# Eight-core attention and feed-forward kernel: context tiles loaded ahead of row tiles, a chain shifted by one unit, a longer warm-up

## The chip, the cores and the metric

The kernel runs on all 8 cores of one Trainium2 chip. Every core executes the same program on its own 128 of the 1,024 query rows. The metric is device time in microseconds of the slowest core; smaller is better.

## What is computed

Two layers, each a cross-attention followed by a feed-forward part, all with residual additions (reference, cut to what matters):

```
x = x + fake_quant(layernorm(x)) @ fake_quant(ctx)          # layer 0 attention: a product with quantised context rows
x = x + base(layernorm(x)) + lora_experts(layernorm(x))     # layer 0 feed-forward, router with 8 experts, top 2
x = x + attention(layernorm(x), ctx; 32 heads, 8 kv heads, rms-normed q and k) @ Wo
x = x + gated_low_rank(layernorm(x))                        # layer 1 feed-forward, 64 experts, top 16
```

`ctx` is 1,024 rows of 1,024 numbers per batch. The second layer needs the keys and values of the whole context, and these don't depend on `x`. The first layer needs the context quantised.

## The kernel before

**Units.** The projections of the second layer are cut into units of 24 matmuls of 128x512 (8 chunks of the inner dimension, three passes each, since every float32 operand is split into a high and a low float16 part). Units 0 to 15 are values: `("V", b, t)`, half `b` of the columns, context tile `t`. Then come 16 key units `("K", b, t)` with 8 query units `("Q", g, 0)` between them, at places that the table `AFTER_K` gives. A unit's result lies in one of 3 PSUM banks (`UNIT_BANKS`), so TensorE starts unit `u` only when VectorE has read unit `u - 3` (`unit_used`). For the first eight units it also needs both parts of context tile `t` (`ct_lo`), and the first unit of a weight block needs each quarter of the block (`w_lo`).

**Splitting.** An operand arrives by DMA as float32. ScalarE writes its high part (`ctx_high` L454, `high` L450), VectorE the low part (`ctx_low` L632, `low` L627). Turned context tiles (`ctx_t`, in the row text `v_mem<-in_ctx_t`) go through a ring of 3 buffers (`RING_T`), row tiles (`ctx_kn`) through another ring of 3 (`RING_N`), weights in quarters of 512 KB through a ring of 5 (`RING_W`, `stage<-in_wblk`). A ring buffer is loaded again only when VectorE is done with it.

**The first layer between the units.** Quantising a row tile takes `ctx_linear` (ScalarE L462), `ctx_round`, `ctx_shift` and a sum (VectorE L638, L643, L650). The layer norm of `x` is `stats` (L654 to L661) and `normalise` (the Newton steps L133 to L142 and L670), whose end is `h_done`. ScalarE and VectorE quantise `h` (L511, L747, L516). The later steps hang on numbers of units: `C1_TURN`, `PRODUCT` (the product with the quantised context), `H2_TURN` (turning the normed rows, L996), `LOW` (router and first half of the base weights), `BASE1`, `LORA` (expert product, after which VectorE adds into `xa`, L783, and takes statistics) and `H3_TURN`.

**What sets the order.** Each engine works through its instructions strictly in the order of the code; nothing is reordered by a scheduler. For every unit `u`, ScalarE and VectorE run `unit(u)` (reading the bank: L488 and L698 for a value unit, L497 and L704 to L708 for a key or query unit), then `between(u)`, then the quarters of weights that `SPLIT_AFTER[u]` lists. SyncE issues all DMAs, also in order, so a wait on a ring holds back all loads behind it. Before the units TensorE runs `WARM_UP` matmuls of ones (L989).

```
                    if u + CTX_EARLY < KT:
                        ctx_low(u + CTX_EARLY)
                    if u < KT:
                        ctx_round(u)
                        ctx_shift(u)
```

Of the kernel before, what the change touches and what calls it, by code (L numbers as in the profile page):

```python
# [20 lines left out]
KT = KV // P  # L21
# [11 lines left out]
PIECES = 4  # L33
# [17 lines left out]

UNITS = [("V", b, t) for b in range(2) for t in range(KT)]
LATE = 3
AFTER_K = {1: 0, 3: 1, 5: 2, 7: 3, 9: 4, 10: 5, 11: 6, 15: 7}
for n in range(2 * KT):
    UNITS += [("K", n // KT, n % KT)] + ([("Q", AFTER_K[n], 0)] if n in AFTER_K else [])
NU = len(UNITS)
NORMED = [u for u in range(NU) if UNITS[u][0] != "V"]
UNIT_BANKS = 3
STARTS = 2  # L60
WARM_UP, WARM_NORM = 9, 12
LAST_UNIT = {(k, b): u for u, (k, b, _) in enumerate(UNITS)}


# [6 lines left out]
for n, (name, _, _) in enumerate(ITEMS):  # L71
# [2 lines left out]
RING_W = 5  # L74
RING_T = 3
RING_N = 3
CTX_EARLY = 5


SPLIT_AFTER = {1: (4,), 3: (5,), 4: (6,), 5: (7,), 6: (8, 9), 7: (10, 11), 8: (12, 13), 9: (14,), 10: (15, 16), 11: (17,),  # L80
# [3 lines left out]

SPLIT_WITH = {0: (56, 57)}
for g in range(NG):
    for c in range(PIECES):
        t = (3, 3, 4, 5)[c] if g == 0 else HG * g + c + max(3 - g, 0)
# [18 lines left out]
ONE_TURN = 18  # L107


C1_TURN, PRODUCT, H2_TURN, LOW, BASE1, LORA, H3_TURN = 5, 9, 11, 12, 13, 14, 16  # L110


class Links:
# [31 lines left out]
def build(nc, x, ctx_kn, ctx_t, mask, quant, wblk, wra, lora_b, bias, normw, wqr, keys_t, out):  # L145
    with ExitStack() as mem:
# [215 lines left out]
        with nc.Block() as block:  # L362

            @block.sync
            def _(sp):
                def load_w(q):
                    item, c = SPLITS[q]
                    name, blk, _ = ITEMS[item]
                    if q >= RING_W:
                        lo_wait(sp, q - RING_W)  # L370
                    if name == "S":
                        src = wra if c == 0 else lora_b
                    else:
                        src = wblk[blk, :, c * PIECE:(c + 1) * PIECE]
                    sp.dma_start(staged(q), src).then_inc(w_in[q % RING_W], 16)

                def load_ctx_t(t):
                    if t >= RING_T:
                        sp.wait_ge(ct_lo, t - RING_T + 1)
                    sp.dma_start(ct_f[t % RING_T], ctx_t[t, :, :]).then_inc(ct_in[t % RING_T], 16)  # L380

                def load_ctx(j):
                    if j >= RING_N:
                        sp.wait_ge(c2_done, j - RING_N + 1)
                    sp.dma_start(ctx_f[j % RING_N], ctx_kn[j, :, :]).then_inc(cn_in[j % RING_N], 16)

                for n in range(STARTS):
                    for half in range(2):
                        cols = start_columns(half)
                        sp.dma_start(ct_f[n][:, cols], ctx_t[n, :, cols]).then_inc(ct_start[n][half], 16)  # L390
                        first = n * PIECE + half * PIECE // 2
                        sp.dma_start(staged(n)[:, cols], wblk[ITEMS[0][1], :, first:first + PIECE // 2])\
                            .then_inc(w_start[n][half], 16)
                for n in range(STARTS, PIECES):
                    if n < RING_T:
                        load_ctx_t(n)
                    load_w(n)
                sp.dma_start(qp[:, :], quant).then_inc(const_in, 16)
                sp.dma_start(nw[:, :], normw).then_inc(const_in, 16)
                sp.dma_start(xa[:, :], x).then_inc(x_in, 16)  # L400
                for n in range(KT - RING_T):
                    load_ctx_t(RING_T + n)
                    if n < RING_N:
                        load_ctx(n)
                    if n:
                        load_w(PIECES + n - 1)
                for n in range(RING_N, 6):
                    load_ctx(n)
                sp.dma_start(biast, bias).then_inc(bias_in, 16)
                load_w(8)  # L410
                load_ctx(6)
                load_w(9)
                load_ctx(7)
                for q in range(10, len(SPLITS)):
                    load_w(q)
                    if q == FIRST["K1"]:
                        sp.dma_start(maskt[:, :], mask).then_inc(mask_in, 16)
                        sp.dma_start(wq[:, :], wqr).then_inc(router_in, 16)
                        sp.dma_start(keys[:, :], keys_t).then_inc(router_in, 16)
                for n in range(2):  # L420
                    sp.wait_ge(y_added, n + 1)
                    sp.dma_start(out[:, n * W512:(n + 1) * W512], x_half(n)).then_inc(out_sent, 16)
                sp.wait_ge(out_sent, 32)
# [20 lines left out]
            def _(act):  # L444
# [12 lines left out]
                def ctx_linear(j):  # L457

                    if j == 0:
                        act.wait_ge(qc_done, 2)  # L460
                    act.wait_ge(cn_in[j % RING_N], 16 * (j // RING_N + 1))
                    nc.scalar.activation(ctx_f[j % RING_N], ctx_f[j % RING_N], ACT.Relu, scale=qc[:, 1:2],  # L462
                                         bias=qp[:, 3:4]).then_inc(c_lin, 1)
# [39 lines left out]
                def between(u):  # L503

                    if u + CTX_EARLY < KT:
                        ctx_high(u + CTX_EARLY)
                    if u < KT:
                        ctx_linear(u)
                    if u == 1:
                        act.wait_ge(h_done, 1)  # L510
                        nc.scalar.activation(h[:, :], h[:, :], ACT.Relu, scale=qc[:, 0:1], bias=qp[:, 1:2])\  # L511
# [110 lines left out]
            def _(dve):  # L622
# [7 lines left out]
                def ctx_low(t):  # L630
                    dve.wait_ge(ct_hi, t + 1)
                    nc.vector.tensor_tensor(ctx_tile(1, t), ct_f[t % RING_T],  # L632
                                            ctx_tile(0, t), ALU.subtract)\
                        .then_inc(ct_lo, 1)

                def ctx_round(j):
                    dve.wait_ge(c_lin, j + 1)
                    nc.vector.tensor_scalar(ctx_f[j % RING_N], ctx_f[j % RING_N], QMAX, RND, ALU.min, ALU.add)\  # L638
                        .then_inc(c_round, 1)
# [28 lines left out]
                def normalise():  # L668
                    rsqrt(nc, link, st[:, 14:15], st[:, 15:16], st[:, 16:17])
                    nc.vector.tensor_scalar(h[:, :], xa[:, :], st[:, 12:13], st[:, 15:16], ALU.subtract, ALU.mult)\  # L670
                        .then_inc(h_done, 1)
# [64 lines left out]
                def between(u):  # L736

                    if u == 0:
                        normalise()
                    if u + CTX_EARLY < KT:  # L740
                        ctx_low(u + CTX_EARLY)
                    if u < KT:
                        ctx_round(u)
                        ctx_shift(u)
                    if u == 2:
                        dve.wait_ge(x_lin, 1)
                        nc.vector.tensor_scalar(h[:, :], h[:, :], QMAX, RND, ALU.min, ALU.add).then_inc(x_round, 1)  # L747
# [112 lines left out]
                        .then_inc(share_used, 1)  # L860


                ctx_low(RING_T)
                dve.wait_ge(x_in, 16)
                stats()
                for t in range(RING_T + 1, CTX_EARLY):
                    ctx_low(t)
                for u in range(NU - LATE):
                    unit(u)
# [445 lines left out]
```

## Time and profile before

| | |
|---|---|
| time before, median of 3 runs | 465.06 us |
| lowest and highest of the 3 runs | 438.26 and 486.94 us |
| span of the profiled execution, slowest core (core 2) | 436.3 us |
| spans of the 8 cores in it | 432.9 to 436.3 us |

The profiled execution is given by its span, from the first to the last instruction. The run whose time fits it is the lowest, 438.26 us: 2.0 us lie around the span. Times inside the profile count from the start of the span; PE is TensorE's matmuls, DVE is VectorE, ACT is ScalarE, SPq the queue from which SyncE issues DMAs.

### The profile page before, as it was taken

To read this page: it belongs to the slowest core of one execution; us is meant where nothing else is said; L and a number is where in the kernel's file an instruction comes from. 1 tells how busy PE (TensorE), PEld (TensorE's weight loads), DVE (VectorE), ACT (ScalarE), POOL (GpSimd) and SP (SyncE) were. 2 spreads that over 40 slices of the span, in tenths; PEclk is the share of its full clock that TensorE was granted. 3 is DMA by queue.
4 is the path that set the end of the run, shared out by engine and by line. 5 is a ranking of instruction groups with operands and counts; after the bars stand their busy time and mean duration, and the time that the engine had idled before them with its cause. 6 is when DMAs were issued, how large, how long until landed. Compare 5 with 4: busy or idle time off the path is not lost.

```text
span 436.3 us, 6071 instructions; the slowest of 8 cores (432.9 to 436.3 us)
## 1 busy us (share of the span) xinstructions
PE 417.1 (96%) x2163; PEld 216.9 (50%) x2164; DVE 356.3 (82%) x771; ACT 272.9 (63%) x533; POOL 7.8 (2%) x13
## 2 busy tenths in 40 slices
PE   4996999999999999999999999999999999999886
PEld 1442444454455445555554555554555555557363
DVE  2668799952599979799986989999998999888962
ACT  3428783402356644666637859888988888797610
POOL 1000000000000000000000000000000000000410
PEclk8899999999999999999999999999999999999969
DMA  7998587642187755487760342436453433345501
GB/s 162 329 284 284 178 259 202 137 144 55 47 189 194 186 159 142 112 189 177 189 159 2 98 96 80 113 98 153 127 154 98 124 118 96 109 127 153 145 2 48
DMA packets 18206, 62.36 MB, mean 143 GB/s; under 512 B 2304, under 2 KB 2432, under 8 KB 18176
## 3 DMA queue, kind: packets, MB, share of 16 engines
q1 hardware_dynamic: 18176, 61.98, 53.2%
q8 instruction: 17, 0.28, 0.3%
q14 instruction: 13, 0.11, 0.1%
HBM read 61.45 MB, written 0.52 MB: 142 GB/s over the span
## 4 chain that ended last, share of the span: by engine, by line
PE 80%; DVE 9%; DMA 7%; issue 1%; ACT 1%; SPq 0%; DVEq 0%; ACTq 0%
PE psum L1023 40%; PE psum L982 14%; PE psum L1100 9%; PE psum L1129 7%; PE psum L1115 6%; DMA v_mem<-in_ctx_t 5%; PE psum L1034 2%; DMA stage<-in_wblk 2%; PE psum L1142 1%; DVE w_mem L627 1%; DVE h L927 1%; DVE c_mem L900 1%; DVE c_mem L632 1%; DVE w_mem L834 1%; PE psum L1054 1%
## 5 line engine op out<-in xcount | busy, mean ns | idle before, releaser
L1023 PE MATMUL psum<-w_mem,c_mem 128*128 128x512 f16 x768 | 172.6, 383 | 9.1 <-DVE w_mem L807 4.9
L1023 PEld LDWEIGHTS psum<-w_mem,c_mem 128*128 128x128 f16 x768 | 75.2, 98 | 99.7 <-issue 7.5
L627 DVE SCALAR_TENSOR_TENSOR w_mem<-stage,w_mem 128x1024 f16<-128x1024 f32 x86 | 102.6, 1218 | 3.1 <-ACT w_mem L450 2.5
L450 ACT ACTIVATE w_mem<-stage 128x1024 f16<-128x1024 f32 x86 | 88.7, 1068 | 8.7 <-DMA stage<-in_wblk 8.7
L497 ACT ACTIVATE junk<-psum 128x128 bf16<-128x128 f32 x96 | 25.3, 281 | 50.1 <-PE psum L1023 50.1
L591 ACT ACTIVATE c_mem<-psum 128x512 f16<-128x512 f32 x64 | 34.7, 596 | 21.4 <-PE psum L1115 21.3
L1100 PE MATMUL psum<-k_mem,q_mem 128*128 128x512 f16 x192 | 46.7, 379 | 0.4 <-DVE stat L834 0.3
L834 DVE CUSTOM_DVE_ANT_0 w_mem<-psum,maskt 128x1024 f32<-128x1024 f32 x32 | 39.0, 1219 | 8.0 <-PE psum L1100 4.5
L982 PE MATMUL psum<-w_mem,h_mem 128*128 128x512 f16 x192 | 43.9, 379 | 1.5 <-DVE h_mem L852 0.7
L1023 PE MATMUL psum<-w_mem,ht 128*128 128x512 f16 x192 | 42.9, 379 | 0.0
L900 DVE TENSOR_TENSOR c_mem<-psum,c_mem 128x512 f16<-128x512 f32 x64 | 41.0, 682 | 1.0 <-ACT c_mem L591 0.9
L536 ACT ACTIVATE w_mem<-w_mem,stat 128x1024 f32<-128x1024 f32 x32 | 36.9, 1154 | 3.7 <-DVE stat L834 3.7
L1129 PE MATMUL psum<-c_mem,v_mem 128*128 128x512 f16 x168 | 38.5, 379 | 0.0
L1115 PE MATMUL psum<-ident,w_mem 128*128 128x128 f32 x256 | 33.2, 273 | 0.0
L1115 PEld LDWEIGHTS psum<-ident,w_mem 128*128 128x128 f32 x256 | 30.0, 140 | 6.2
L488 ACT ACTIVATE v_mem<-psum 128x512 f16<-128x512 f32 x16 | 9.4, 589 | 32.8 <-PE psum L1023 32.8
L1100 PEld LDWEIGHTS psum<-k_mem,q_mem 128*128 128x128 f16 x192 | 18.6, 98 | 21.7 <-DVE stat L834 0.6
L1023 PEld LDWEIGHTS psum<-w_mem,ht 128*128 128x128 f16 x192 | 18.8, 98 | 21.1
L982 PEld LDWEIGHTS psum<-w_mem,h_mem 128*128 128x128 f16 x192 | 18.6, 98 | 21.4 <-issue 2.4
L549 ACT ACTIVATE w_mem<-w_mem,stat 128x1024 f32<-128x1024 f32 x25 | 28.7, 1149 | 0.0
L698 DVE SCALAR_TENSOR_TENSOR v_mem<-psum,v_mem 128x512 f16<-128x512 f32 x16 | 11.0, 686 | 18.3 <-ACT v_mem L488 18.3
L1129 PEld LDWEIGHTS psum<-c_mem,v_mem 128*128 128x128 f16 x168 | 16.4, 98 | 16.7
(156 smaller groups left out, 390.6 us busy)
## 6 DMA issues: line engine op xcount, KB each, us to landing
stage<-in_wblk SPq DMA_DIRECT2D x94, 512.0 KB, 5.1
k_mem<-in_ctx_kn SPq DMA_DIRECT2D x8, 512.0 KB, 5.8
v_mem<-in_ctx_t SPq DMA_DIRECT2D x6, 512.0 KB, 11.9
v_mem<-in_ctx_t SPq DMA_DIRECT2D x4, 256.0 KB, 7.7
stage<-in_wblk SPq DMA_DIRECT2D x4, 256.0 KB, 8.1
stage<-in_wra SPq DMA_DIRECT2D x1, 544.0 KB, 6.8
xa<-in_x SPq DMA_DIRECT2D x1, 512.0 KB, 10.5
q_mem<-in_bias SPq DMA_DIRECT2D x1, 512.0 KB, 5.9
```

The lines of the kernel that those rows point to most:

```text
L450: nc.scalar.activation(parts(q, 0), staged(q), ACT.Copy, scale=WSC).then_inc(w_hi, 1)
L536: nc.scalar.activation(prob[r], prob[r], ACT.Exp, bias=stat[:, 0, r:r + 1], scale=-1.0, accum_out=stat[:, 1, r:r + 1]).then_inc(exped, 1)
L549: nc.scalar.activation(prob[r], prob[r], ACT.Copy, scale=stat[:, 2, r:r + 1]).then_inc(normed[0], 1)
L591: nc.scalar.activation(pt[g % 2][0][:, 4 * c:4 * c + 4, i * P:(i + 1) * P], turn_bank[c].rearrange("p (k n) -> p k n", k=4), ACT.Copy).the ...
L627: nc.vector.scalar_tensor_tensor(parts(q, 1), staged(q), WSC, parts(q, 0), ALU.mult, ALU.subtract)\
L834: nc.vector.tensor_tensor_reduce(out=prob[r].rearrange("p (n w) -> p n w", n=2), in0=psum[:, score_bank(t):score_bank(t) + 2, :], in1=mask ...
L900: nc.vector.tensor_tensor(part[1], turn_bank[c].rearrange("p (k n) -> p k n", k=4), part[0], ALU.subtract).then_inc(p_lo, 1)
L982: ins = nc.tensor.matmul(dst, left[k][l], right[k][r], start=(first and k == 0 and (l, r) == PASSES[0]), stop=(last and k == n - 1 and (l, ...
L1023: ins = nc.tensor.matmul(bank[u % UNIT_BANKS], left, w[r][:, k, :], start=(k == 0 and (l, r) == PASSES[0]), stop=(k == KC - 1 and (l, r) = ...
L1100: ins = nc.tensor.matmul(bank[score_bank(t) + n], qt[l][:, t, :], kt[r][:, g, n * W512:(n + 1) * W512], start=((l, r) == PASSES[0]), stop= ...
L1115: ins = nc.tensor.transpose(turn_bank[c][:, j * P:(j + 1) * P], prob[t % RING_E][:, k * P:(k + 1) * P], ident[:, :])
L1129: ins = nc.tensor.matmul(value_bank(g), v[l][:, g // HG, k, g % HG * P:(g % HG + 1) * P], pt[g % 2][r][:, k, :], start=(k == 0 and (l, r) ...
```

## The change

- SyncE issues turned context tiles 3 and 4 ahead of the transfer of `x`. Behind `x` the order is tile 5, row tile 0, tile 6, row tile 1, tile 7, then weight quarters 4 to 7 alternating with row tiles 2 to 5.
- Row tile `j` is quantised after unit `j + 2` instead of after unit `j` (the last two both after unit 8, `ROWS_AFTER`).
- `CTX_EARLY` is 4 instead of 5: the turned tile split between two units is tile `u + 4`.
- VectorE takes the statistics of `x` after reading unit 0, directly ahead of `normalise`; before, they stood ahead of unit 0.
- The second block of value weights (quarters 4 to 7) is split after units 3, 4, 5, 6 instead of 1, 3, 4, 5, and later quarters move with it up to quarter 33 (`SPLIT_AFTER`).
- `PRODUCT` to `H3_TURN` are one unit later, `C1_TURN` stays. The first query unit comes after key unit 2, not 1.
- `WARM_UP` is 20 instead of 9.

```diff
-AFTER_K = {1: 0, 3: 1, 5: 2, 7: 3, 9: 4, 10: 5, 11: 6, 15: 7}
+AFTER_K = {2: 0, 3: 1, 5: 2, 7: 3, 9: 4, 10: 5, 11: 6, 15: 7}
-WARM_UP, WARM_NORM = 9, 12
+WARM_UP, WARM_NORM = 20, 12
-CTX_EARLY = 5
+CTX_EARLY = 4
+ROWS_AFTER = {2: (0,), 3: (1,), 4: (2,), 5: (3,), 6: (4,), 7: (5,), 8: (6, 7)}
-SPLIT_AFTER = {1: (4,), 3: (5,), 4: (6,), 5: (7,), 6: (8, 9), 7: (10, 11), 8: (12, 13), 9: (14,), 10: (15, 16), 11: (17,),
-               13: (18, 19), 14: (20, 21), 15: (22, 23), 16: (24, 25), 17: (26, 27), 18: (28, 29), 19: (30, 31),
+SPLIT_AFTER = {3: (4,), 4: (5,), 5: (6,), 6: (7,), 7: (8,), 8: (9,), 9: (10, 11), 10: (12, 13), 11: (14, 15), 12: (16, 17),
+               14: (18, 19, 20), 15: (21, 22), 16: (23, 24), 17: (25, 26), 18: (27, 28), 19: (29, 30), 20: (31, 32), 21: (33,), 22: (34, 35), 23: (36, 37), 25: (38, 39), 26: (40, 41), 27: (42, 43), 28: (44, 45),
-C1_TURN, PRODUCT, H2_TURN, LOW, BASE1, LORA, H3_TURN = 5, 9, 11, 12, 13, 14, 16
+C1_TURN, PRODUCT, H2_TURN, LOW, BASE1, LORA, H3_TURN = 5, 10, 12, 13, 14, 15, 17
+                load_ctx_t(RING_T)
+                load_ctx_t(RING_T + 1)
                 sp.dma_start(xa[:, :], x).then_inc(x_in, 16)
-                for n in range(KT - RING_T):
-                    load_ctx_t(RING_T + n)
-                    if n < RING_N:
+                for n in range(3):
+                    load_ctx_t(RING_T + 2 + n)
+                    if n < 2:
                         load_ctx(n)
-                    if n:
-                        load_w(PIECES + n - 1)
-                for n in range(RING_N, 6):
-                    load_ctx(n)
-                sp.dma_start(biast, bias).then_inc(bias_in, 16)
+                for n in range(PIECES):
+                    load_w(PIECES + n)
+                    load_ctx(n + 2)
...
-                    if u < KT:
-                        ctx_linear(u)
+                    for j in ROWS_AFTER.get(u, ()):
+                        ctx_linear(j)
...
                     if u == 0:
+                        dve.wait_ge(x_in, 16)
+                        stats()
                         normalise()
...
-                ctx_low(RING_T)
-                dve.wait_ge(x_in, 16)
-                stats()
-                for t in range(RING_T + 1, CTX_EARLY):
+                for t in range(RING_T, CTX_EARLY):
                     ctx_low(t)
```

The order on VectorE around units 0 to 2, before. Its rows are turned tile 3 (L632), statistics of `x`, tile 4, the reading of unit 0 (L698), normalise to L670, tile 5, row tile 0 (L638, L643), the reading of unit 1.

```order
L632 TENSOR_TENSOR c_mem<-v_mem,c_mem 128x1024
L654 BN_STATS st<-xa 128x6 x2
...
L632 TENSOR_TENSOR c_mem<-v_mem,c_mem 128x1024
L698 SCALAR_TENSOR_TENSOR v_mem<-psum,v_mem 128x512
...
L670 TENSOR_SCALAR h<-xa,st 128x1024
L632 TENSOR_TENSOR c_mem<-v_mem,c_mem 128x1024
L638 TENSOR_SCALAR k_mem<-k_mem 128x1024
L643 TENSOR_SCALAR k_mem<-k_mem 128x1024
L698 SCALAR_TENSOR_TENSOR v_mem<-psum,v_mem 128x512
```

And in the changed kernel (its line numbers are 1 to 3 higher: L633 is the context split, L699 the reading of a value unit):

```order
L633 TENSOR_TENSOR c_mem<-v_mem,c_mem 128x1024
L699 SCALAR_TENSOR_TENSOR v_mem<-psum,v_mem 128x512
L655 BN_STATS st<-xa 128x6 x2
...
L671 TENSOR_SCALAR h<-xa,st 128x1024
L633 TENSOR_TENSOR c_mem<-v_mem,c_mem 128x1024
L699 SCALAR_TENSOR_TENSOR v_mem<-psum,v_mem 128x512
L633 TENSOR_TENSOR c_mem<-v_mem,c_mem 128x1024
L699 SCALAR_TENSOR_TENSOR v_mem<-psum,v_mem 128x512
L633 TENSOR_TENSOR c_mem<-v_mem,c_mem 128x1024
L639 TENSOR_SCALAR k_mem<-k_mem 128x1024
```

The statistics stand behind the reading of unit 0, tile 4 behind normalise, and units 1 and 2 are read ahead of the first row tile.

The order on VectorE around the expert product, before: the adds into `xa` (L783), statistics, two quarters, the reading of value unit 15 (L698), normalise to L670, two quarters, then the first key unit (L704 and on).

```order
L698 SCALAR_TENSOR_TENSOR v_mem<-psum,v_mem 128x512
L783 SCALAR_TENSOR_TENSOR xa<-psum,xa 128x512 x2
L654 BN_STATS st<-xa 128x6 x2
...
L627 SCALAR_TENSOR_TENSOR w_mem<-stage,w_mem 128x1024 x2
L698 SCALAR_TENSOR_TENSOR v_mem<-psum,v_mem 128x512
L133 TENSOR_SCALAR st<-st 128x1
...
L670 TENSOR_SCALAR h<-xa,st 128x1024
L627 SCALAR_TENSOR_TENSOR w_mem<-stage,w_mem 128x1024 x2
L704 TENSOR_SCALAR ss<-ss 128x4
```

And in the changed kernel:

```order
L628 SCALAR_TENSOR_TENSOR w_mem<-stage,w_mem 128x1024 x3
L699 SCALAR_TENSOR_TENSOR v_mem<-psum,v_mem 128x512
L786 SCALAR_TENSOR_TENSOR xa<-psum,xa 128x512 x2
L655 BN_STATS st<-xa 128x6 x2
...
L628 SCALAR_TENSOR_TENSOR w_mem<-stage,w_mem 128x1024 x2
L705 TENSOR_SCALAR ss<-ss 128x4
...
L709 TENSOR_TENSOR h_mem<-psum,ss 128x512
...
L671 TENSOR_SCALAR h<-xa,st 128x1024
L628 SCALAR_TENSOR_TENSOR w_mem<-stage,w_mem 128x1024 x2
```

The unit read between the adds and normalise was a value unit (one instruction) and is now the first key unit (twelve instructions, L705 to L709).

On TensorE, around the same place, before:

```order
L982 MATMUL psum<-q_mem,hgt 128x512 x6
L1023 MATMUL psum<-w_mem,c_mem 128x512 x48
L996 MATMUL psum<-ident,h 128x128 x8
L1023 MATMUL psum<-w_mem,c_mem 128x512 x24
L1034 MATMUL psum<-ident,h_mem 128x128 x4
```

And in the changed kernel:

```order
L982 MATMUL psum<-q_mem,hgt 128x512 x6
L1023 MATMUL psum<-w_mem,c_mem 128x512 x48
L1034 MATMUL psum<-ident,h_mem 128x128 x4
L996 MATMUL psum<-ident,h 128x128 x8
L1023 MATMUL psum<-w_mem,c_mem 128x512 x24
```

Two units still lie between the expert product (L982) and the turning of `h` (L996), now with the turning of the first key unit (L1034) ahead of it; but the two are key units 16 and 17, where they were units 15 and 16.

## Rows read from the trace of the kernel before

**Rows 1.** Page, part 1: busy us (share of the span) and instructions by engine

```profile
PE 417.1 (96%) x2163; PEld 216.9 (50%) x2164; DVE 356.3 (82%) x771; ACT 272.9 (63%) x533; POOL 7.8 (2%) x13
```

**Rows 2.** Windows, TensorE of core 2: stretch, PE busy (matmuls), granted clock, DMA share, GB/s

```profile
0.00:49.00 49.00, 38.65 (x161) 0.93 0.82 244
49.00:260.00 211.00, 210.91 (x1056) 1.00 0.59 149
```

**Rows 3.** Timeline, TensorE of core 2: start, us, what [idle before <-releaser]

```profile
1.28 3.89 PE L989 MATMUL psum<-ones 128*128 128x512 f16 x9 [1.28 <-POOL off L431]
9.76 1.44 PE L1023 MATMUL psum<-w_mem,c_mem 128*128 128x512 f16 x3 [4.59 <-DVE w_mem L807]
28.61 5.34 PE L1023 MATMUL psum<-w_mem,c_mem 128*128 128x512 f16 x24 [0.28 <-DVE v_mem L698]
36.70 5.34 PE L1023 MATMUL psum<-w_mem,c_mem 128*128 128x512 f16 x24 [2.75 <-DVE v_mem L698]
49.04 20.88 PE L1023 MATMUL psum<-w_mem,c_mem 128*128 128x512 f16 x96 [0.55 <-DVE v_mem L698]
```

**Rows 4.** Timeline, VectorE of core 2, units 0 to 3

```profile
18.44 2.58 DVE L627 SCALAR_TENSOR_TENSOR w_mem<-stage,w_mem 128x1024 f16<-128x1024 f32 x2 [2.24 <-ACT w_mem L450]
22.90 1.23 DVE L632 TENSOR_TENSOR c_mem<-v_mem,c_mem 128x1024 f16<-128x1024 f32 x1 [0.36 <-ACT c_mem L454]
33.39 1.23 DVE L632 TENSOR_TENSOR c_mem<-v_mem,c_mem 128x1024 f16<-128x1024 f32 x1 [2.27 <-ACT c_mem L454]
35.87 0.68 DVE L698 SCALAR_TENSOR_TENSOR v_mem<-psum,v_mem 128x512 f16<-128x512 f32 x1
48.20 0.69 DVE L698 SCALAR_TENSOR_TENSOR v_mem<-psum,v_mem 128x512 f16<-128x512 f32 x1 [1.85 <-ACT v_mem L488]
```

**Rows 5.** Timeline, ScalarE of core 2: high parts of turned tiles 3 and 5

```profile
21.75 1.06 ACT L454 ACTIVATE c_mem<-v_mem 128x1024 f16<-128x1024 f32 x1 [1.98 <-DMA v_mem<-in_ctx_t]
32.30 1.06 ACT L454 ACTIVATE c_mem<-v_mem 128x1024 f16<-128x1024 f32 x1 [5.28 <-DMA v_mem<-in_ctx_t]
```

**Rows 6.** Windows, TensorE of core 0, columns as in rows 2

```profile
7.00:8.00 1.00, 0.00 (x0) 0.68 1.00 234
```

**Rows 7.** Timeline, TensorE of core 0, its warm-up

```profile
1.28 3.41 PE L989 MATMUL psum<-ones 128*128 128x512 f16 x9 [1.28 <-POOL off L431]
```

**Rows 8.** Timeline, SyncE's queue of core 2: the transfer of x

```profile
9.54 0.45 SPq L400 DMA_DIRECT2D xa<-in_x  x1
```

**Rows 9.** DMA issues from 8 to 14 us: KB each, median us to landing

```profile
v_mem<-in_ctx_t SPq DMA_DIRECT2D x2, 512.0 KB, 11.7
xa<-in_x SPq DMA_DIRECT2D x1, 512.0 KB, 10.5
```

**Rows 10.** Timeline, VectorE of core 2: statistics and normalise, three times

```profile
24.05 1.28 DVE L654 BATCH_NORM_STATS2 st<-xa 128x6 f32<-128x512 f32 x2
28.39 0.14 DVE L133 TENSOR_SCALAR st<-st 128x1 int32<-128x1 int32 x1
30.31 0.81 DVE L670 TENSOR_SCALAR h<-xa,st 128x1024 f32<-128x1024 f32 x1
113.85 1.29 DVE L783 SCALAR_TENSOR_TENSOR xa<-psum,xa 128x512 f32<-128x512 f32 x2
117.03 2.36 DVE L627 SCALAR_TENSOR_TENSOR w_mem<-stage,w_mem 128x1024 f16<-128x1024 f32 x2
122.19 0.81 DVE L670 TENSOR_SCALAR h<-xa,st 128x1024 f32<-128x1024 f32 x1
125.38 0.17 DVE L704 TENSOR_SCALAR ss<-ss 128x4 f32<-128x4 f32 x1
127.56 0.69 DVE L708 TENSOR_TENSOR h_mem<-psum,ss 128x512 f32<-128x512 f32 x1
```

**Rows 11.** Timeline, TensorE of core 2: the two units behind the expert product, turning

```profile
113.65 10.52 PE L1023 MATMUL psum<-w_mem,c_mem 128*128 128x512 f16 x48
124.01 1.04 PE L996 MATMUL psum<-ident,h 128*128 128x128 f32 x8
```

More of the change, by code:

```diff
@@ L413, in _ @@
                 load_ctx(7)
+                sp.dma_start(biast, bias).then_inc(bias_in, 16)
                 for q in range(10, len(SPLITS)):
@@ L741, in between @@
                         ctx_low(u + CTX_EARLY)
-                    if u < KT:
-                        ctx_round(u)
-                        ctx_shift(u)
+                    for j in ROWS_AFTER.get(u, ()):
+                        ctx_round(j)
+                        ctx_shift(j)
                     if u == 2:
```

1 row of the table SPLIT_AFTER is left out of this document.

## The prediction

> **What bounds the kernel now.** First the busy shares: TensorE is busy for 417.1 of 436.3 us, so about 19 us can be had at all without removing work [rows 1]. Then the windows: in the first 49 us TensorE is busy for 38.65, so it stands for 10.35; in the 211 us behind them it is busy for 210.91, at full granted clock [rows 2]. The rest is in the tail, which the change doesn't touch. So whatever the change brings must come from the first 49 us, and it arrives at the end only if TensorE stays closed up behind them. The timeline shows where TensorE stands: 4.59 us between the warm-up and the first real matmul at 9.76, then 2.75 us ahead of unit 4 (start 36.70), and it reaches unit 6 at 49.04 [rows 3]. The releaser of unit 4 is the reading of unit 1's bank (L698 at 35.87, end 36.55), though unit 1 was long computed. VectorE is in order: ahead of that read stands the split of turned tile 5, which waited 2.27 us and began at 33.39, since ScalarE in turn waited 5.28 us for the tile's DMA, until 32.30 [rows 4, 5]. That DMA shared the queue with x, three row tiles and two weight quarters that nobody needed yet. The read of unit 3 at 48.20 waits in the same way behind work of the first layer, and releases unit 6 [rows 3, 4].
>
> **Durations used.** A unit is 24 matmuls, 5.18 us start to start (5.34 with its modelled end, or 20.88 for four) [rows 3]; a context or weight split takes 1.15 us of VectorE in a row of them (1.23 alone, 2.36 for two), a read of a value unit 0.6, both after subtracting the overlap of neighbours [rows 4, 10]. Statistics of x take 1.8 (an estimate from the 1.28 row and its small followers), normalise 2.7 (28.39 to 31.12) [rows 10]. Between VectorE's end and the matmul it releases lie 0.15 us (36.55 to 36.70).
>
> **Part 1, the warm-up.** The nine matmuls of core 2 take 3.89 us, 0.43 each; on core 0 they take 3.41, so some of them already ran at 0.216 [rows 3, 7]. The clock then fell to half during the eighth microsecond on core 0, some 3 us after its last warm-up matmul at 4.69 [rows 6, 7]. Twenty matmuls, nine at 0.43 and eleven at 0.216, end near 7.6, 2.2 us ahead of the first real one. If the clock is still full then, the first 36 matmuls cost less and units 0 to 2 are limited by the last two weight quarters instead (L627 ends at 19.7 and 21.0 [rows 4]): 19.8 plus six portions of 1.3 us is 27.6, against 28.33 before. Gain 0.7. Bounds: 0 if the clock falls anyway; if all twenty ran at 0.43 they would end at 9.9, a loss of 0.1. The Trainium skill (TensorE: Matmul & The Clock Gate, "What's actually happening") has the half clock as the default and activity as what lifts it; by that alone the 4.59 us gap costs a second cold start and the 2.2 us one may not. The fall on core 0 agrees with it; whether 2.2 us are short enough no row shows. I take 0.7, the nearest case.
>
> **Part 2, units 3 to 5.** The queue behind the fourth weight quarter (landed about 18.7) now holds tile 3, tile 4, x, tile 5, row tile 0, tile 6. x landed at 9.54 + 10.5 = 20.0, and tile 3 at 21.75 [rows 5, 8, 9], so a 512 KB transfer takes 1.5 us here, up to 2.3 in the slower stretch until 32.3 (three transfers behind tile 4). So tile 3 lands at 20.2, tile 4 at 21.8, x at 23.6 (23.2 to 25.6), tile 5 at 25.6, tile 6 by 30 to 32. VectorE does tile 3 from 22.5, reads unit 0 at 25.7 to 26.3, and then does statistics (28.1) and normalise (30.8): the wait for x that is added costs nothing, with 1 to 3 us in hand. Queued behind it are tile 4 (31.9), the read of unit 1 (32.5), tile 5 (33.6), the read of unit 2 (34.2). TensorE ends unit 3 at 32.8 and can go on with unit 4 at once (needs 31.9 and 32.5 + 0.15), with unit 5 at 38.0 too. So 2.75 and 0.67 us of waiting go. What is late next is thin: unit 4 has 0.15 us of slack. Each microsecond more on VectorE there costs a microsecond.
>
> **Part 3, units 6 to 10.** The row tiles come two units later, so the read of unit 3 stands only behind one row tile and the quantising of x: about 39.2 to 39.9, against 48.20 [rows 4]. Tile 7's load waits for tile 4's split at 31.9, lands near 37, and is split at 41.4; unit 7 needs it at 48.8. Unit 6 starts at 38.0 + 5.18 + 0.44 for the turning of the quantised rows = 43.6, against 49.04: **5.4 us gained** (part 1's 0.7 is in it). From there VectorE's work in a unit is a read 0.6, a row tile 2.1 and a quarter 1.15 = 3.85 us of 5.18, so it catches up. Its end of the fourth new value quarter (after unit 6) is 57.3, needed at 54.0 + 3.9 = 57.9: no stall, 0.6 in hand. All row tiles are done at 66.0, the product starts at 69.6. Normalise behind it ends at 83.9; the turning wants it at 83.9: a stall of 0.1.
>
> **Part 4, where the chain meets the keys.** Call the end of the expert product L (113.7 by this sum, with unit 15 done; before 113.65 with unit 15 still to come [rows 11]; the gain stands at 5.3). Before, VectorE did adds and statistics in 3.2 us (113.85 to 117.03), two quarters, a value unit, normalise to 123.0, and the turning began at 124.01: 1 us to spare [rows 10, 11]. Now three things are later:
> Quarter 21, the last of the first key block, is split after unit 15, behind the adds: L + 3.2 + 1.2 + 0.1 = L + 4.5. Unit 16 starts at L and wants it after 18 matmuls, L + 3.9. Stall 0.6 to 0.7.
> Between statistics and normalise stands unit 16, a key unit: it ends at L + 5.9, VectorE begins 1.2 us behind it (125.38 against 113.65 + 10.52 = 124.17) and takes 2.8 to 128.25 [rows 10]: L + 9.9. Normalise ends at L + 12.6. TensorE wants to turn after units 16 and 17 and one turning: 5.18 x 2 + 0.7 + 0.44 = L + 11.5. Stall 1.1 to 1.3.
> The low part of the turned rows then comes behind two quarters (2.3), the reading of unit 17 (2.8) and its low part (0.6): the first query unit is delayed by 0.4.
> Together with the 0.1 above, 2.5 us are given back. Bounds: 0.9 (if a stall in one place covers the next, and only the 1.1 less small change is paid), to 3.5 (each key unit with two quarters costs VectorE 2.8 + 0.6 + 2.3 = 5.7 us of 5.62, so a lag isn't recovered until the next unit without quarters).
>
> **The rest at nothing.** The 11 extra matmuls lie in the gap of 4.59; moved quarters 22 to 33 stand at least one unit ahead of their use; the bias transfer moves behind row tile 7 and is needed only at 84. SyncE's queue waits for row tiles at 37 to 57, and holds back quarters 5 to 9 behind them; they are taken from 47 on, 3 us or more after landing. If that cover went, value unit 8 at 54 would wait for them.
>
> **Sum.** 438.3 (the profiled execution: span 436.3 plus 2.0, the lowest of the runs; their median is 465.06 and 6% above it, and I forecast an execution like the profiled one) - 5.3 - 0 + 2.4 (what is given back without the 0.1, already in 5.3) = 435.4. Start gain between 2.7 (the waits of unit 4 alone) and 6.0, given back 0.9 to 3.5: 433.2 to 439.1.
>
> **Rivals.**
> A. The hand-over at the keys costs nothing or little, because the units around it are shorter of work than I add up: 438.3 - 5.3 + 0.5 = 433.5. For it: the 1 us of reserve before. Against: the key unit's 2.8 us demonstrably stand in between now.
> B. Slower than before. x lands too late: it is issued behind the ring wait of tile 4 and behind two more tiles. The chain decides from 26.3 us on, when VectorE reaches the wait; everything on VectorE stands behind it. Before, tile 5 landed only at 32.3 [rows 5]. If x came at 32.3, 6.0 us late, unit 6 would start at 49.5 and the 2.4 be paid too: 438.3 + 0.5 + 2.4 = 441.2. Against: only three transfers lie between the weights and x's end.
> C. The start moves but doesn't gain: another wait (tile 6 or 7, or quarters 4 to 7 behind row tiles) takes 3 us: 438.4, no change.
> D. The clock. The same page of the Trainium skill (the caution on the peak-current limiter, in "Wait — 56ns, not 53.3ns?") budgets 1.95 GHz for all cores at dense matmuls. Here 211 us at 99.9% busy were granted 1.00 [rows 2], so this execution doesn't bear it out. As a mechanism from rows: if a denser start made one of four such stretches run at 0.8, 210.91 / 4 x 0.25 = 13 us more, 448.
>
> **How the numbers follow.** Forecast 0.50, A 0.20, B 0.08, C 0.18, D 0.04. No case but D and an unforeseen gain leaves the 2% around 438.3 (8.8 us), about what a measurement of this kernel can tell from no change. Faster by more would need all 10 us of the start: 0.04. Slower by more: 0.05. Within: 0.91. The range 431.5 to 440.5 holds the forecast, A, C and half of B.
>
> **What would show it.** Right: warm-up matmuls end near 7.6 with the clock staying up; unit 4 behind unit 3 without a gap; unit 6 at 43 to 44.5; new idle time ahead of the last third of unit 16 and of the turning of h (L996) near 126, where TensorE had none; the span at about 433.5. Wrong: a wait of VectorE for x near 26 us, idle time ahead of unit 8, or no new idle time near 118 and 126.

## The result and the profile after

The changed kernel took 436.5 us in the median of six runs (lowest 436.07); its ratio to the kernel before is **0.9951, interval 0.9933 to 0.9970**: 2.1 us of 438.3 faster. The median of all runs of the kernel before, 451.59 us with the new ones, can't be set against it, since several of them were disturbed by a lower clock; the ratios here leave such runs out. Forecast were 435.4 us, so 2.9 us faster, in a range of 431.5 to 440.5.

The page of the changed kernel, part 1 (busy us, share, instructions):

```profile
PE 419.1 (97%) x2175; PEld 217.3 (50%) x2175; DVE 355.5 (82%) x771; ACT 272.8 (63%) x533; POOL 7.8 (2%) x13
```

The timeline of TensorE, slowest core (now core 0), the start. It answers to [rows 3]:

```profile
1.28 7.24 PE L989 MATMUL psum<-ones 128*128 128x512 f16 x20 [1.28 <-POOL off L432]
10.35 0.81 PE L1023 MATMUL psum<-w_mem,c_mem 128*128 128x512 f16 x3 [1.83 <-DVE w_mem L810]
...
20.32 23.62 PE L1023 MATMUL psum<-w_mem,c_mem 128*128 128x512 f16 x108 [0.73 <-DVE w_mem L628]
43.78 0.61 PE L1045 MATMUL psum<-ident_b,k_mem 128*128 128x128 bf16 x8
44.23 26.06 PE L1023 MATMUL psum<-w_mem,c_mem 128*128 128x512 f16 x120
```

Units 3 to 5 now run in one piece (the 108 matmuls begin within unit 1), and the first real matmuls take 0.27 us each with their modelled end where they took 0.48. There is no gap ahead of unit 4 or unit 6.

The first three real matmuls take 0.81 us on all eight cores, so at full clock. But between 11 and 18 us, while the first matmuls wait for parts of the weights and tiles, the granted clock fell on five cores (1, 3, 4, 5, 7) to 0.50 for 3 to 4 us. Windows of TensorE on core 1, then one of core 2, where it stayed up (columns as in [rows 2]):

```profile
11.00:14.00 3.00, 1.04 (x4) 0.99 1.02 389
14.00:17.00 3.00, 3.00 (x8) 0.50 0.94 290
```

```profile
14.00:17.00 3.00, 2.89 (x14) 1.00 0.94 270
```

In 3 us core 1 does 8 matmuls and core 2 does 14. The five cores start unit 6 at 44.5 in the mean, the three others at 43.6. Further on in the timeline of core 0 stand the new gaps, answering to [rows 11]:

```profile
112.87 1.46 PE L982 MATMUL psum<-q_mem,hgt 128*128 128x512 f16 x6
114.17 4.05 PE L1023 MATMUL psum<-w_mem,c_mem 128*128 128x512 f16 x18
118.84 6.65 PE L1023 MATMUL psum<-w_mem,c_mem 128*128 128x512 f16 x30 [0.62 <-DVE w_mem L628]
125.32 0.60 PE L1034 MATMUL psum<-ident,h_mem 128*128 128x128 f32 x4
127.10 1.09 PE L996 MATMUL psum<-ident,h 128*128 128x128 f32 x8 [1.17 <-DVE h L671]
128.03 5.34 PE L1023 MATMUL psum<-w_mem,c_mem 128*128 128x512 f16 x24
```

Unit 16 stops after 18 of its 24 matmuls for a weight quarter, and the turning of `h` waits for normalise. The gap that is printed is counted from a modelled end; start to start, unit 16 lost 118.84 - 114.17 - 18 x 0.216 = 0.8 us and the turning 127.10 - 125.32 - 0.44 = 1.3 us. VectorE in the same stretch, answering to [rows 10]:

```profile
114.37 1.29 DVE L786 SCALAR_TENSOR_TENSOR xa<-psum,xa 128x512 f32<-128x512 f32 x2
...
117.56 2.36 DVE L628 SCALAR_TENSOR_TENSOR w_mem<-stage,w_mem 128x1024 f16<-128x1024 f32 x2
121.52 0.17 DVE L705 TENSOR_SCALAR ss<-ss 128x4 f32<-128x4 f32 x1 [1.60 <-ACT junk L498]
...
123.69 0.69 DVE L709 TENSOR_TENSOR h_mem<-psum,ss 128x512 f32<-128x512 f32 x1
124.30 0.14 DVE L133 TENSOR_SCALAR st<-st 128x1 int32<-128x1 int32 x1
...
126.23 0.81 DVE L671 TENSOR_SCALAR h<-xa,st 128x1024 f32<-128x1024 f32 x1
```

VectorE idles for 1.60 us until the first key unit can be read, while the statistics for normalise have been ready since 117.5: only the order keeps it from working.

**The account over all cores.** One core says too little here, as the cores differ by up to 3.5 us in their start. The table has the start of four steps from each core's TensorE timeline, as the mean of the eight cores, and the mean span. In the changed kernel one unit (5.18) more lies ahead of the product, and one turning (0.44) more ahead of the turning of h.

| kernel | unit 6 | product (L1052) | expert product (L982) | turning of h (third) | span |
|---|---|---|---|---|---|
| before | 48.75 | 69.46 | 112.04 | 123.70 | 434.7 |
| changed | 44.18 | 70.08 | 112.82 | 127.04 | 432.6 |

At unit 6 the gain is 4.6 us (48.75 - 44.18). At the turning of h 123.70 + 5.18 + 0.44 - 127.04 = 2.3 are left: from the expert product to the turning the changed kernel takes 14.2 us where 11.66 + 0.44 = 12.1 would do. From there to the end both take the same, 311.0 against 305.6 + 5.6. The span gains 2.1. These are means of one profile of each kernel; three profiles of the changed kernel start unit 6 at 43.6 to 44.5, two of the kernel before at 48.7 and 48.9.

### The profile page after: what moved, and what is told of

It reads as the page before. It is cut to its first block, busy times and chain, and to the rows that moved or that the text cites. A ratio compares the mean times of both kernels' runs of the same rounds, so it can differ in the third digit from the quotient of the medians.

```text
span 434.3 us, 6093 instructions; the slowest of 8 cores (429.7 to 434.3 us)
## 1 busy us (share of the span) xinstructions
PE 419.1 (97%) x2175; PEld 217.3 (50%) x2175; DVE 355.5 (82%) x771; ACT 272.8 (63%) x533; POOL 7.8 (2%) x13
## 4 chain that ended last, share of the span: by engine, by line
PE 83%; DVE 10%; DMA 3%; issue 2%; SPq 1%; ACT 1%; DVEq 0%
PE psum L1023 42%; PE psum L982 13%; PE psum L1100 9%; PE psum L1129 7%; PE psum L1115 6%; DMA stage<-in_wblk 3%; DVE w_mem L628 2%; PE psum L1034 2%; PE psum L1142 1%; DVE h L927 1%; DVE c_mem L900 1%; DVE w_mem L837 1%; PE psum L1054 1%; PE psum L1210 1%; SPq L390 1%
## 5 line engine op out<-in xcount | busy, mean ns | idle before, releaser
L1023 PE MATMUL psum<-w_mem,c_mem 128*128 128x512 f16 x768 | 170.4, 379 | 4.0 <-DVE w_mem L810 2.2
L982 PE MATMUL psum<-w_mem,h_mem 128*128 128x512 f16 x192 | 43.9, 379 | 1.5 <-DVE h_mem L855 0.7
L982 PEld LDWEIGHTS psum<-w_mem,h_mem 128*128 128x128 f16 x192 | 18.5, 98 | 21.4 <-issue 2.4
L699 DVE SCALAR_TENSOR_TENSOR v_mem<-psum,v_mem 128x512 f16<-128x512 f32 x16 | 11.0, 687 | 18.5 <-ACT v_mem L489 18.5
L1129 PEld LDWEIGHTS psum<-c_mem,v_mem 128*128 128x128 f16 x168 | 16.4, 98 | 16.7
```

What stands on the lines that cost most here:

```text
L982: ins = nc.tensor.matmul(dst, left[k][l], right[k][r], start=(first and k == 0 and (l, r) == PASSES[0]), stop=(last and k == n - 1 and (l, ...
L1023: ins = nc.tensor.matmul(bank[u % UNIT_BANKS], left, w[r][:, k, :], start=(k == 0 and (l, r) == PASSES[0]), stop=(k == KC - 1 and (l, r) = ...
L1129: ins = nc.tensor.matmul(value_bank(g), v[l][:, g // HG, k, g % HG * P:(g % HG + 1) * P], pt[g % 2][r][:, k, :], start=(k == 0 and (l, r) ...
```

## Experiments

Fourteen runs in four series on three chips (the first two series on one chip), each timed beside the kernel before on the same chip. "Mean core" is the mean that the table above explains. The first theory was that of the prediction: the start gains by VectorE's freed queue, and VectorE's order at the keys gives half of it back. The rivals: the one-unit shift is harmless and the gaps only show a VectorE that is short of time; or the order of the loads is what gains.

**Closing the gaps at the keys.**

```diff
-               14: (18, 19, 20), 15: (21, 22), ...
+               14: (18, 19, 20, 21), 15: (22,), ...
...
                         link.wait()
                         stats()
-                    if u == LORA + 1:
                         normalise()
```

> The changed kernel with quarter 21 split after unit 14 instead of 15, and the third normalise directly behind its statistics, ahead of the first key unit. Theory (the start gains 4.6 us on the mean core, the hand-over at the keys gives 2.6 back as DVE order): the gaps of 0.62 before the last six matmuls of unit 16, of 1.17 before the turning of h and the 0.29 before the first query unit go, normalise ends at L + 5.9 instead of L + 12.6 (L: end of the expert product); the span is 2.0 to 2.5 us shorter than the changed kernel's, about 434.2 us, ratio to the kernel before 0.990. Rival (the gaps only show a deficit of VectorE, which is 90% busy there, and come back in the next key units): the gaps reappear within units 17 to 23 and the time stays within 0.5 us of the changed kernel.

Measured: 434.56 us, ratio **0.9872 (0.9857 to 0.9886)**. On the mean core unit 6 starts at 44.05, the turning of h at 124.78, 2.3 us ahead of the changed kernel, span 430.4. The run `e6_third` repeats it below. The timeline of TensorE on core 5 of `e6_third` has no gap left:

```profile
112.66 1.46 PE L981 MATMUL psum<-q_mem,hgt 128*128 128x512 f16 x6
113.95 10.52 PE L1022 MATMUL psum<-w_mem,c_mem 128*128 128x512 f16 x48
124.31 0.60 PE L1033 MATMUL psum<-ident,h_mem 128*128 128x128 f32 x4
124.75 1.04 PE L995 MATMUL psum<-ident,h 128*128 128x128 f32 x8
125.62 5.34 PE L1022 MATMUL psum<-w_mem,c_mem 128*128 128x512 f16 x24
```

And VectorE on the same core has the third normalise ahead of the key unit:

```profile
117.34 0.15 DVE L133 TENSOR_SCALAR st<-st 128x1 int32<-128x1 int32 x1
...
119.28 0.81 DVE L671 TENSOR_SCALAR h<-xa,st 128x1024 f32<-128x1024 f32 x1
120.01 1.22 DVE L628 SCALAR_TENSOR_TENSOR w_mem<-stage,w_mem 128x1024 f16<-128x1024 f32 x1
121.14 0.16 DVE L705 TENSOR_SCALAR ss<-ss 128x4 f32<-128x4 f32 x1
```

VectorE does the same work, and from 113 to 260 us no gap comes back on any core of either profile: it was order, not a lack of time.

**Only quarter 21 earlier** (the first of the two edits alone).

> The changed kernel with only quarter 21 split after unit 14 instead of 15. Theory: the gap in unit 16 (0.62, some 0.8 with the modelled end) goes, the gap before the turning of h stays at 1.1 to 1.2 since normalise hangs on the end of unit 16, which comes 0.8 earlier; time 0.7 us below the changed kernel. Rival (normalise is late for VectorE's whole backlog, not for unit 16): the second gap grows by what the first gives back and the time is that of the changed kernel.

Measured: 437.33 us, ratio 0.9939 (0.9924 to 0.9954). From the expert product to the turning of h 13.4 us (113.56 to 126.99) instead of 14.2: the 0.8 went as expected, and the printed gap ahead of the turning stayed at 1.18. The time, expected 0.7 us below the changed kernel, doesn't show it: unit 6 came 0.7 later in this profile (44.92), and the three profiles of the changed kernel itself differ by 1 us there.

**Only normalise earlier** (the second edit alone).

> The changed kernel with only the third normalise moved directly behind its statistics; quarter 21 stays behind it, split after unit 15. Theory: quarter 21 is then split at L + 3.2 + 2.7 + 1.2 = L + 7.2 and unit 16 waits for it from L + 3.9, a gap of some 3.3, while the gap before the turning of h goes; from the expert product to the turning of h some 14.2 to 14.5 us as in the changed kernel, time within 0.5 us of it. Rival (normalise alone is what is late): 1.3 us faster than the changed kernel.

Measured: ratio 1.0103 (1.0081 to 1.0126), on another chip than the first two series. On that chip the kernel with both edits has 1.0001 (`e6_again` below), so the missing first edit costs 1.0% there, 4.3 us on the mean core between the expert product and the turning (16.4 against 12.1). The gap of 3.3 is there. But 12.1 + 3.3 = 15.4 is already 1 us more than the 14.2 to 14.5 expected, a mistake in that sum, and the clock adds another. Core 0, TensorE's timeline and windows (columns as in [rows 2]):

```profile
118.94 4.05 PE L1022 MATMUL psum<-w_mem,c_mem 128*128 128x512 f16 x18
126.26 8.29 PE L1022 MATMUL psum<-w_mem,c_mem 128*128 128x512 f16 x30 [3.27 <-DVE w_mem L628]
```

```profile
124.00:126.00 2.00, 0.00 (x0) 1.00 0.01 4
126.00:128.00 2.00, 1.74 (x5) 0.55 0.39 88
128.00:130.00 2.00, 2.00 (x7) 0.60 0.82 246
```

Behind the gap the granted clock is 0.55 to 0.60, so mostly at the lower of its two levels (1.2 of 2.4 GHz), and the 30 matmuls take 8.29 us where they took 6.65 in the changed kernel. The wait costs itself and 1.6 us of slow matmuls. The gap is 3.3 us on all eight cores; on cores 0, 1, 3 and 6 the clock fell behind it, and the way takes 17.2 us, on the other four it stayed up, and the way takes 15.5. So quarter 21 pays its 0.8 alone, and the earlier normalise pays only behind it.

**The start alone**, with the chain, `AFTER_K` and the splits from unit 13 on as before.

```diff
-AFTER_K = {2: 0, ...}
+AFTER_K = {1: 0, ...}
-C1_TURN, PRODUCT, H2_TURN, LOW, BASE1, LORA, H3_TURN = 5, 10, 12, 13, 14, 15, 17
+C1_TURN, PRODUCT, H2_TURN, LOW, BASE1, LORA, H3_TURN = 5, 9, 11, 12, 13, 14, 16
```

> The changed kernel with the chain, AFTER_K and the splits from unit 13 on as in the kernel before: the start alone. Theory: row tile 7 is quantised at 66 to 66.7 on VectorE, unit 9 ends near 64.9 on the mean core, so the product waits 1.5 to 2 us; normalise behind it is late by 0 to 1; nothing is lost at the keys. Time 0 to 1 us below the changed kernel (435.5 to 436.5). Rival (the one-unit shift costs what it costs and the start alone would keep all 4.6): 434.

Measured: 436.88 us, ratio 0.9934 (0.9919 to 0.9949), as the changed kernel. The expected wait, core 6, TensorE's timeline:

```profile
67.57 0.38 PE L1052 MATMUL psum<-h_mem,ones 128*128 128x512 f16 x1 [1.57 <-DVE k_mem L644]
```

The time is a little above the 435.5 to 436.5 expected. On the mean core the way from unit 6 to the product is 22.45 us against 20.71 before, 1.7 lost; from the expert product to the turning it is 11.65 as before. So the shift by one unit avoids 1.7 us at the product and, in the order in which it was made, costs 2.3 behind it.

**The warm-up taken back to 9**, and **20 warm-up matmuls in the kernel before** (one number each).

> The changed kernel with 9 warm-up matmuls instead of 20. Theory of the prediction: the granted clock falls to half before the first real matmul and stays there for some 5 us, unit 2 ends 0.7 us later, and since VectorE's chain (unit 0, x, normalise, tile 4) hangs on unit 0's end, unit 6 and the end come 0.7 us later. Rival 1: the weight quarters limit the start at either clock: no difference. Rival 2: more, 1.5 us or above, if the half clock lasts past unit 0.

> The kernel before with 20 warm-up matmuls. Theory: units 0 to 2 end 0.7 us sooner but unit 4 waits for the read of unit 1 behind turned tile 5, which hangs on a DMA, so nothing or 0.3 us reaches unit 6 and the end (48.5 to 48.8 on the mean core). Rival (a cold clock at the start costs its matmuls wherever they stand): 0.7 to 1 us faster.

Measured: with 9 in the changed kernel 438.07 us, ratio 0.9946 (0.9930 to 0.9963); unit 6 at 45.38, 35.7 us behind the first real matmul (9.70), where the changed kernel takes 34.6 (9.56 to 44.18): about 1 us later, 0.7 were expected. In eight other profiles (three of the changed kernel, `e6_norm_ahead`, `e6_third`, `e5_quarter21`, `e7_start_alone` and `e4_x_first`), which share 20 warm-up matmuls and this start, the way takes 34.3 to 35.1, so the difference is 0.6 to 1.4. The ratio doesn't show it: the changed kernel has 0.9949 on the same chip. With 20 in the kernel before: ratio 0.9993 (0.9979 to 1.0007), unit 6 at 48.71 against 48.75. Windows of core 7 with 9 warm-up matmuls, and of core 0 of the changed kernel:

```profile
10.00:12.00 2.00, 1.44 (x4) 1.00 0.94 352
12.00:14.00 2.00, 2.00 (x5) 1.00 1.04 407
```

```profile
10.00:12.00 2.00, 1.27 (x6) 1.00 1.00 385
12.00:14.00 2.00, 1.70 (x9) 1.00 1.10 382
```

Five matmuls in 2 us without a pause are 0.4 each, the lower clock level, though the clock column says 1.00 here; the count of matmuls has to be read beside it. The first three real matmuls take 1.44 us on seven of the eight cores with 9 warm-up matmuls, 0.81 on all eight with 20. The longer warm-up gives nothing at unit 6 as long as unit 4 waits for a DMA through VectorE's queue, and about 1 us there once it doesn't; that this reaches the end is not shown.

**Row tiles taken up at once again**, loads as in the change.

```diff
-ROWS_AFTER = {2: (0,), 3: (1,), 4: (2,), 5: (3,), 6: (4,), 7: (5,), 8: (6, 7)}
+ROWS_AFTER = {j: (j,) for j in range(KT)}
```

> The changed kernel with row tile j taken up after unit j again (ROWS_AFTER = {j: (j,)}), the loads in the changed order. Theory (the two units of delay clear VectorE's way to the reads of units 1 to 3): row tiles 0 and 1 stand ahead of the reads of units 1 and 2, unit 4 starts about 1.3 us late, unit 6 at 45.5 on the mean core instead of 44.2, and the time is 1.3 us longer. Rival (the order of the loads alone makes the gain, VectorE has room): no difference. Rival 2 (ScalarE then waits for row tiles whose transfers stand behind turned tiles): 3 us or more.

Measured: ratio **1.0169 (1.0146 to 1.0191)**, slower than both kernels. Cores 4 to 7 of the profile (granted clock 0.988 and more) start unit 6 at 47.9 and the product at 76.9, where the changed kernel on that chip (`a_again`) has 44.5 and 70.4. The first theory's 1.3 us was too little; the second rival holds. ScalarE and TensorE of core 4:

```profile
40.93 1.24 ACT L463 ACTIVATE k_mem<-k_mem,qp,qc 128x1024 f32<-128x1024 f32 x1 [7.58 <-DMA k_mem<-in_ctx_kn]
```

```profile
33.86 10.52 PE L1023 MATMUL psum<-w_mem,c_mem 128*128 128x512 f16 x48 [1.31 <-DVE v_mem L699]
46.44 0.61 PE L1045 MATMUL psum<-ident_b,k_mem 128*128 128x128 bf16 x8 [2.06 <-ACT k_mem L517]
```

ScalarE waits 7.6 us for row tile 2, which SyncE issues behind turned tile 7. The 1.3 us of unit 4 are there as summed, and the 2.1 ahead of the turning of the quantised rows (L1045) end when ScalarE, late by this wait, has written them. Another 3.1 us are lost between unit 6 and the product (29.0 against 25.9 on the changed kernel), on core 4 half of them in a gap of 1.55 that a weight quarter's split on VectorE ends; that this too goes back to the late row tiles is likely, not shown.

**x ahead of tiles 3 and 4**, and **the loads in the old order**.

```diff
+                sp.dma_start(xa[:, :], x).then_inc(x_in, 16)
                 load_ctx_t(RING_T)
                 load_ctx_t(RING_T + 1)
-                sp.dma_start(xa[:, :], x).then_inc(x_in, 16)
```

> The changed kernel with the transfer of x ahead of turned tiles 3 and 4 again. Theory: x has 1 to 3 us in hand either way, and tile 3 is wanted by VectorE only at 22.5 to 23, so the order of these two is worth 0 to 0.3 us. Rival (turned tiles ahead of x is where the start's gain comes from): unit 4 late by the 1.5 us of one transfer.

Measured: 437.5 us, ratio 0.9955 (0.9937 to 0.9972), beside 0.9949 for the changed kernel on that chip. The order of these loads is worth nothing that can be measured, as the theory has it.

> The changed kernel with SyncE's order of loads up to weight quarter 7 as in the kernel before (x, then turned tile, row tile and weight quarter in turn). Theory: what counts is that VectorE and ScalarE take row tiles up two units later; tile 5 then lands at 32.3 and tile 6 at 36.4, VectorE reads unit 2 at 35.8 and unit 3 at 43.2, and unit 6 starts 0 to 1 us later than in the changed kernel (44.4 to 45.4 on the mean core). Rival (turned tiles ahead in the queue make the gain): VectorE waits for tiles 5 and 6 as before, unit 4 at 36.7, unit 6 at 47 or later, 3 us lost.

Measured: ratio 1.0011 (0.9997 to 1.0026), unit 6 at 45.82; but this run fell on the chip with the lower clock, on which the closed-gap kernel was level with the kernel before too (next paragraph). Beside that one (unit 6 at 45.12, product at 74.17) it has 45.82 and 74.14. So the old order of loads costs 0.7 us at unit 6 and nothing at the product, and doesn't bring back the waits of the kernel before: the delay of the row tiles makes the gain, the order of the loads only supports it. The changed kernel itself was not run on that chip, so this rests on the two profiles with the lower clock.

**How firm is it?** The changed kernel and the closed-gap kernel (both edits at the keys) twice more each, and the kernel before against itself.

> The changed kernel itself, beside the next three on one chip. Expected ratio to the kernel before 0.995 again, and on the mean core: unit 6 at 44.2, the turning of h at 127.0.

> The first kernel of this series (quarter 21 after unit 14, normalise directly behind the statistics) a second time: ratio to the kernel before 0.985 to 0.990, the turning of h at 124.8 on the mean core, no gap between 14 and 260 us.

> The kernel before, profiled beside the next two on one chip. If the low granted clock (0.81) that the last series showed between 30 and 90 us comes from the chip alone, this profile has it for as many us as the next two; if it comes with a start in which TensorE doesn't stand, this one has less of it: it stands for 3 to 4 us before unit 6. On a chip without such stretches all three show 1.00 from 16 to 400 us.

> The changed kernel. Ratio 0.995 where the clock stays at 1.00 from 16 to 400 us; where it falls to 0.81 at 30 to 90 us, each 5.2 us unit in it takes 6.4 and the ratio is 1.000 to 1.005.

> Quarter 21 after unit 14 and normalise directly behind the statistics. 2.2 us below the changed kernel on the mean core wherever it runs, since the gaps that it closes lie behind 110 us; ratio 0.987 to 0.990 at full clock, 0.995 to 1.000 where the clock falls at the start.

The changed kernel: 0.9949 (0.9934 to 0.9965), unit 6 at 44.53 and the turning of h at 127.40 on the mean core, 0.3 to 0.4 later than expected; and 0.9933 (0.9909 to 0.9958), unit 6 at 43.58. The kernel before against itself: 1.0000 (0.9981 to 1.0019), unit 6 at 48.90. Its clock was expected at 1.00 from 16 us on. It isn't: on four of its cores, and on three in the first profile, it fell to 0.50 for about 3 us behind the wait ahead of unit 4. The closed-gap kernel: 0.9880 (0.9848 to 0.9911) in the fourth series, but **1.0001 (0.9983 to 1.0019)** in the third, where 0.987 to 0.990 were expected. Windows of core 6, that third series, and then the first one:

```profile
42.00:46.00 4.00, 4.00 (x24) 0.88 0.78 177
46.00:50.00 4.00, 4.00 (x17) 0.81 0.93 344
50.00:54.00 4.00, 4.00 (x17) 0.81 0.87 277
```

```profile
42.00:46.00 4.00, 4.00 (x26) 1.00 1.04 321
46.00:50.00 4.00, 4.00 (x21) 1.00 0.97 306
50.00:54.00 4.00, 4.00 (x20) 1.00 0.97 295
```

With the clock granted at 0.81, 17 matmuls fit in 4 us instead of 20 or 21, and the way from unit 6 to the product takes 29.1 us on the mean core instead of 25.9. Where the clock was full behind 20 us the kernel is 1.2% faster, where it fell in the start the gain is gone. The kernel before wasn't profiled on that chip, but its times are on record: 441.2 us in the median of 22 runs, against 438.9 to 440.1 in the other series, so it lost 1 to 2 us there. The closed-gap kernel lost 7 (434.1 to 434.5, and 441.3). The mean clock over the run went the same way: the kernel before had 0.979 there and 0.986 in the first series, the closed-gap kernel 0.978 and 0.993. So this chip grants less to both, and it costs the kernel with the denser start several times as much. Whether the denser start brings the clock down further, or the waits of the kernel before take up most of what a lower clock costs, is open.

## Why the prediction was right or wrong

- **The step that failed: the gain at the start, too large by 0.8 us.** Predicted were 5.4 us at unit 6 (49.04 to 43.6), measured are 4.6 on the mean core (48.75 to 44.18). About 0.3 is the start taken from core 2 alone, which was 0.3 us behind the mean of the cores before. The other 0.6 is part 1, "If the clock is still full then": it took the clock as full through the first units, and the bounds asked only whether it would fall ahead of them. On the three cores where it stayed up unit 6 starts at 43.6, as predicted; on the five where it fell between 11 and 18 us, at 44.5. Over the eight profiles named under the warm-up, the lower clock stands between 8 and 20 us on 27 of 64 cores, which start unit 6 at 44.9 in the mean; the other 37 start it at 43.7. In the fourth series only two of eight cores fell, and the pair of profiles there gives 48.90 - 43.58 = 5.3 us at unit 6, with a ratio of 0.9933, so 2.9 us of 439. The size that was forecast is the one without the fall.
- **The wait ahead of unit 4, and its cause**: right. Units 3 to 5 run without a gap, and the wait for x costs nothing; `e4_x_first` shows that x had time in hand.
- **The warm-up**: 0.7 predicted, about 1 measured at unit 6, and nothing in the kernel before, for the reason given. The clock stayed up over the pause between warm-up and work (1.8 us on core 0, 0.7 to 2.7 on all); with 9 matmuls it was down. What followed on five cores was not foreseen, as the first item says. The warm-up ended at 7.2 to 8.7 us, not near 7.6 on all.
- **Given back at the keys**: 2.5 predicted. Measured are 0.8 in unit 16 (0.6 to 0.7 predicted), 1.3 at the turning (1.1 to 1.3), 0.3 ahead of the first query unit (0.4) and 0.1 at the second turning (0.1): 2.5. This isn't luck: each wait came where and as large as it was summed, the 0.62 and 1.17 of the printed gaps on all eight cores. The edit that removes it gives 2.2 us of span.
- **Everything else at nothing**: right; from the turning of h to the end the two kernels take the same time to 0.2 us.
- **Rival A** (the hand-over costs little) is refuted by the gaps; **B** and **C** (x late, another wait takes over) didn't occur, though the run with the row tiles at once shows how near C was: the order of loads without the delay loses 7 us against the kernel before. **D** (a clock of 0.8 in the denser part) was given 0.04. It didn't occur in the three profiles of the changed kernel, but in the third series it did for the closed-gap kernel and two variants of the changed one, and took 7 us from the former, where D's sum had 13. The Trainium skill (TensorE: Matmul & The Clock Gate, the caution on the peak-current limiter in "Seeing it yourself") names 13/16 of the clock, 0.81, as what to budget for dense work on all cores. Single windows of that series between 20 and 90 us agree with the figure, those of `e6_again` behind 110 us and those of the other series, with 1.00 at 45 to 400 us, don't.
- The sum: -5.3 + 2.4 = -2.9 predicted, -4.6 + 2.5 = -2.1 measured.

## What to carry to other kernels

When a chain of small steps is shifted against a stream of units, look at what kind of unit each step now stands behind: one instruction became twelve here, and half of a gain of 4.6 us went into two waits that moving one quarter and one call removed (ratio 0.987 instead of 0.995). A gain that hangs on the start of each core is read from all cores, before and after, not from the slowest, and the granted clock of each is read beside it: a warm-up that gets the clock up can lose it again while the first work still comes in portions. And an edit that gives nothing alone (the warm-up) can be worth something once the wait that hid it is gone (about 1 us at unit 6 here), so such edits are tried again after each wait removed.

## What the runs showed of the hardware

- The length of a pause of TensorE didn't decide alone whether its clock fell. One of 3.3 us in dense work brought it down on four cores and left it up on the four others of the same run (`e9_norm_only`). In the kernel before, the wait ahead of unit 4 brought it to 0.50 for about 3 us on cores 3, 4 and 5 (2.2 to 2.5 us), and not on cores 0 and 2 (2.8 us). The pauses of 1.2 us at the keys, in three profiles of the changed kernel, and of 1.6 us in `e7_start_alone` left it up on all cores.
- After a warm-up that had it at full level, the clock fell again to 0.50 on five of eight cores while the first 512-column matmuls came in portions of three with gaps of 0.6 to 2.7 us ahead of them; those cores were 0.9 us later at unit 6.
- The granted clock differed between chips: with the same kernel it was 1.00 on all cores from 20 to 400 us in two series, and between 0.81 and 1.00 from 20 to 90 us, by core and window, in another; that cost 3.2 us between unit 6 and the product.
- In the first microseconds the clock column can read 1.00 while matmuls take 0.4 us each; the count of matmuls in the window tells.
